# Row-scaled recurrence step on one core: tiles of four rows in three slots instead of two rows in four, with a new order on VectorE and in the last stores

## The edit

Tiles have four rows for each partition (32 KB in one run), and there are three slots and 32 tiles. VectorE does a tile's dots and shifts, dot and shift in turn, ahead of the mixes of the tile before it. `products` has one row in place of two, and each dot waits for the one before. alphas and bias are staged in the last slot's initial buffer, each in 16 parts with gaps between them, so that this buffer's first load waits until TensorE has spread bias. At the end, the X of the last two tiles is loaded ahead of their initial; the last initial comes in five pieces (three of a row, two of half a row), and the store of the last tile but one is issued by SyncE, behind the last loads.

```diff
-ROWS = 2
-SLOTS = 4
-PIECES = 2
+ROWS = 4
+SLOTS = 3
+SPRAY = 16
+PAD = 4
...
+    PREV, LAST = TILES - 2, TILES - 1
+    PIECES = [(r, 0, D) for r in range(ROWS - 1)] + [(ROWS - 1, 0, D // 2), (ROWS - 1, D // 2, D // 2)]
...
-        products = sbuf("products", [PARTITIONS, ROWS, D])
-        alphas_row = sbuf("alphas_row", [1, D])
-        bias_row = sbuf("bias_row", [1, D])
+        products = sbuf("products", [PARTITIONS, D])
+        staging = init_tiles[0:1, SLOTS - 1].rearrange("p r d -> p (r d)")
+        def staged(i):
+            return staging[:, i * STAGED:(i + 1) * STAGED].rearrange("p (a d) -> p a d", a=SPRAY)[:, :, 0:PART]
+        alphas_row, bias_row = staged(0), staged(1)
...
 # SyncE
+            load_x(0, 0)
+            load_init(0, 0)
+            load_x(1, 1)
+            for s in range(2, SLOTS):
+                load_x(s, s)
+                load_init(s - 1, s - 1)
+            sp.wait_ge(bias_spread, BANKS)
+            load_init(SLOTS - 1, SLOTS - 1)
...
+            for n in (PREV, LAST):
+                load_x_again(n // SLOTS, n, n % SLOTS)
+            load_init_again(PREV // SLOTS, PREV, PREV_SLOT)
+            sp.wait_ge(stored[LAST_SLOT], LAST // SLOTS * DMA_DONE)
+            for i, (r, c, w) in enumerate(PIECES):
+                sp.dma_start(init_tiles[:, LAST_SLOT, r, c:c + w],
+                             tile_of(initial, LAST)[:, r, c:c + w]).then_inc(last_init_loaded[i], DMA_DONE)
+            sp.wait_ge(mixes_done, (PREV + 1) * ROWS)
+            sp.dma_start(tile_of(out, PREV), init_tiles[:, PREV_SLOT]).then_inc(stored[PREV_SLOT], DMA_DONE)
...
 # VectorE
+            def dots_and_shifts(k, s):
+                dve.wait_ge(x_loaded[s], k * DMA_DONE + DMA_DONE)
+                for r in range(ROWS):
+                    dot(k * SLOTS + s, s, r)
+                    shift(s, r)
...
-            with dve.Fori(1, PASSES - 1) as n:
-                for s in range(SLOTS):
-                    dots(n, s)
-                    shifts(s)
-                    mixes(n, s)
+            mixes(0, 0)
+            dots_and_shifts(0, 1)
+            with dve.Fori(0, PERIODS) as k:
+                for s in range(1, SLOTS - 1):
+                    dots_and_shifts(k, s + 1)
+                    mixes(k, s)
+                dots_and_shifts(k + 1, 0)
+                mixes(k, SLOTS - 1)
+                dots_and_shifts(k + 1, 1)
+                mixes(k + 1, 0)
+            for n in range(PERIODS * SLOTS + 1, LAST):
+                dots_and_shifts((n + 1) // SLOTS, (n + 1) % SLOTS)
+                mixes(n // SLOTS, n % SLOTS)
+            mix_last()
```

More of the change, by code:

```diff
@@ L36, in rec_scale_program @@
     BANKS = D // BANK
-    assert B % TILE_ROWS == 0 and D % BANK == 0 and D % PIECES == 0 and TILES % SLOTS == 0
+    PREV, LAST = TILES - 2, TILES - 1
+    PREV_SLOT, LAST_SLOT = PREV % SLOTS, LAST % SLOTS
+    assert B % TILE_ROWS == 0 and D % BANK == 0 and D % SPRAY == 0
     assert 2 * BANKS <= 8
-    PASSES = TILES // SLOTS
+    PIECES = [(r, 0, D) for r in range(ROWS - 1)] + [(ROWS - 1, 0, D // 2), (ROWS - 1, D // 2, D // 2)]
     with ExitStack() as ctx:
@@ L62, in rec_scale_program @@
         init_loaded = [sem(f"init_loaded{s}") for s in range(SLOTS)]
-        last_init_loaded = [sem(f"last_init_loaded{i}") for i in range(ROWS * PIECES)]
+        last_init_loaded = [sem(f"last_init_loaded{i}") for i in range(len(PIECES))]
+        stored = [sem(f"stored{s}") for s in range(SLOTS)]
         last_stored = sem("last_stored")
-        last_mixes_done = sem("last_mixes_done")
-        stored = [sem(f"stored{s}") for s in range(SLOTS)]
         dots_done = sem("dots_done")
@@ L69, in rec_scale_program, with tile_of, bank_of_row @@
         mixes_done = sem("mixes_done")
[L71 to L80, removed]
+        last_mixes_done = sem("last_mixes_done")
+        def tile_of(dram, n):
+            return dram[bass.ds(n * TILE_ROWS, TILE_ROWS), :].rearrange("(p r) d -> p r d", p=PARTITIONS)
+        def bank_of_row(row, b):
+            parts = BANK // PART
+            return row[:, b * parts:(b + 1) * parts, :]
         block = ctx.enter_context(nc.Block())
@@ L85, in _ @@
         def _(sp):
[L86 to L94, removed]
-            for s in range(SLOTS):
-                sp.dma_start(x_tiles[:, s], tile_of(X, s * TILE_ROWS)).then_inc(x_loaded[s], DMA_DONE)
-                sp.dma_start(init_tiles[:, s], tile_of(initial, s * TILE_ROWS)).then_inc(init_loaded[s], DMA_DONE)
@@ L100, in _, with load_x @@
-            with sp.Fori(1, PASSES - 1) as n:
-                for s in range(SLOTS):
[L102 to L113, removed]
+            def load_x(n, s):
+                sp.dma_start(x_tiles[:, s], tile_of(X, n)).then_inc(x_loaded[s], DMA_DONE)
@@ new lines, in load_init, with load_x_again, load_init_again @@
+            def load_init(n, s):
+                sp.dma_start(init_tiles[:, s], tile_of(initial, n)).then_inc(init_loaded[s], DMA_DONE)
+            def load_x_again(k, n, s):
+                sp.wait_ge(mixes_done, k * (SLOTS * ROWS) + (s + 1 - SLOTS) * ROWS)
+                load_x(n, s)
+            def load_init_again(k, n, s):
+                sp.wait_ge(stored[s], k * DMA_DONE)
+                load_init(n, s)
+            load_x(0, 0)
+            load_init(0, 0)
+            load_x(1, 1)
@@ new lines, in _ @@
+            for s in range(2, SLOTS):
[3 more added lines that the diff above has]
+            load_init(SLOTS - 1, SLOTS - 1)
+            LOADS = PREV // SLOTS
+            with sp.Fori(1, LOADS) as k:
+                for s in range(SLOTS):
+                    load_x_again(k, k * SLOTS + s, s)
+                    load_init_again(k, k * SLOTS + s, s)
+            for n in range(LOADS * SLOTS, PREV):
+                load_x_again(n // SLOTS, n, n % SLOTS)
+                load_init_again(n // SLOTS, n, n % SLOTS)
@@ L120, in _ @@
             for b in range(BANKS):
-                cols = slice(b * BANK, (b + 1) * BANK)
-                nc.tensor.matmul(alphas_all[:, cols], ones[:], alphas_row[:, cols],
+                nc.tensor.matmul(alphas_all[:, b * BANK:(b + 1) * BANK], ones[:], bank_of_row(alphas_row, b),
                                  start=True, stop=True).then_inc(alphas_spread, 1)
@@ L125, in _ @@
             for b in range(BANKS):
-                cols = slice(b * BANK, (b + 1) * BANK)
-                nc.tensor.matmul(bias_all[:, cols], ones[:], bias_row[:, cols],
+                nc.tensor.matmul(bias_all[:, b * BANK:(b + 1) * BANK], ones[:], bank_of_row(bias_row, b),
                                  start=True, stop=True).then_inc(bias_spread, 1)
@@ L131, in _, with dot, shift, mixes @@
         def _(dve):
-            def dots(n, s):
-                dve.wait_ge(x_loaded[s], n * DMA_DONE + DMA_DONE)
-                for r in range(ROWS):
[L135 to L140, removed]
-                for r in range(ROWS):
[L142 to L150, removed]
+            def dot(n, s, r):
+                if not isinstance(n, int) or n or r:
+                    dve.wait_ge(dots_done, n * ROWS + r)
+                nc.vector.tensor_tensor_reduce(
+                    out=products[:], in0=x_tiles[:, s, r], in1=alphas_all[:], scale=1.0,
+                    scalar=0.0, op0=ALU.mult, op1=ALU.add,
+                    accum_out=scales[:, s, r:r + 1]).then_inc(dots_done, 1)
+            def shift(s, r):
+                nc.vector.tensor_tensor(x_tiles[:, s, r], x_tiles[:, s, r], bias_all[:],
+                                        ALU.add).then_inc(shifts_done, 1)
+            def dots_and_shifts(k, s):
+                dve.wait_ge(x_loaded[s], k * DMA_DONE + DMA_DONE)
+                for r in range(ROWS):
+                    dot(k * SLOTS + s, s, r)
+                    shift(s, r)
+            def mixes(k, s):
+                dve.wait_ge(dots_done, (k * SLOTS + s) * ROWS + ROWS)
+                dve.wait_ge(shifts_done, (k * SLOTS + s) * ROWS + ROWS)
+                dve.wait_ge(init_loaded[s], k * DMA_DONE + DMA_DONE)
+                for r in range(ROWS):
                     nc.vector.scalar_tensor_tensor(
@@ L158, in mix_last @@
                 dve.wait_ge(shifts_done, TILES * ROWS)
[L159 to L165, removed]
+                for i, (r, c, w) in enumerate(PIECES):
+                    dve.wait_ge(last_init_loaded[i], DMA_DONE)
+                    nc.vector.scalar_tensor_tensor(
+                        out=init_tiles[:, LAST_SLOT, r, c:c + w], in0=init_tiles[:, LAST_SLOT, r, c:c + w],
+                        scalar=scales[:, LAST_SLOT, r:r + 1], in1=x_tiles[:, LAST_SLOT, r, c:c + w],
+                        op0=ALU.mult, op1=ALU.add).then_inc(last_mixes_done, 1)
@@ L167, in _ @@
             nc.vector.memset(ones[:], 1.0).then_inc(ones_ready, 1)
             dve.wait_ge(alphas_spread, BANKS)
-            dots(0, 0)
+            dve.wait_ge(x_loaded[0], DMA_DONE)
+            for r in range(ROWS):
+                dot(0, 0, r)
```

(39 more changed lines are left out.)

2 lines of the change are left out of this document (added).

## What the kernel has to compute

```python
B, D = (16384, 2048)                 # all float32
def rec(initial, X, alphas, bias):   # initial, X: (B, D); alphas: (D, 1); bias: (D,)
    scale = X @ alphas               # one dot product for each row
    return initial * scale + X + bias
```

## The kernel as it stood

| what | value |
|---|---|
| median of three runs | 943.84 us |
| the profiled execution: span; its own time is one of the three runs (943.83 to 944.17) | 942.2 us |
| VectorE busy | 859.3 us, 91% |
| TensorE busy | 14.0 us, 1% |
| bytes read, written | 268.45 MB, 134.22 MB |
| mean rate over the span | 427 GB/s |
| queue of the loads, of the stores | 66.8%, 33.3% of 16 DMA engines |

### One profiled run, no edit

One profiled execution on the slowest core, in us unless ns is written; L12 is line 12 of the kernel. 1 busy time (PEld: TensorE's weight loads), 2 busy tenths in 40 slices (PEclk: granted clock), 3 DMA queues, 4 the chain that ended last, 5 costly groups with the idle time before them and its releaser, 6 DMA issues. The chain is left out here.

```text
span 942.2 us, 1529 instructions
## 1 busy us (share of the span) xinstructions
PE 14.0 (1%) x16; PEld 5.2 (1%) x16; DVE 859.3 (91%) x515; POOL 0.2 (0%) x4
## 2 busy tenths in 40 slices
PE   5000000000000000000000000000000000000000
PEld 2000000000000000000000000000000000000000
DVE  4999999989989998899999988989889898898997
POOL 0000000000000000000000000000000000000000
DMA  9999999999999999999999999999999999999998
GB/s 383 425 429 432 433 430 431 431 434 429 431 431 434 427 433 431 431 430 431 433 430 431 431 431 431 429 433 430 431 431 432 430 431 432 430 432 431 431 431 344
DMA packets 28517, 402.69 MB, mean 427 GB/s; under 512 B 3170, under 2 KB 3170, under 8 KB 4194
## 3 DMA queue, kind: packets, MB, share of 16 engines
q1 hardware_dynamic: 18864, 268.44, 66.8%
q10 hardware_dynamic: 9652, 134.24, 33.3%
HBM read 268.45 MB, written 134.22 MB: 427 GB/s over the span
## 5 line engine op out<-in xcount | busy, mean ns | idle before, releaser
L135 DVE CUSTOM_DVE_ANT_0 products<-x_tiles,alphas_all 128x2048 f32<-128x2048 f32 x128 | 287.6, 2284 | 76.3 <-DMA x_tiles<-in_r_X_dram 66.6
L151 DVE SCALAR_TENSOR_TENSOR init_tiles<-init_tiles,scales,x_tiles 128x2048 f32<-128x2048 f32 x126 | 290.2, 2343 | 0.0
L142 DVE TENSOR_TENSOR x_tiles<-x_tiles,bias_all 128x2048 f32<-128x2048 f32 x128 | 286.6, 2280 | 2.3 <-PE bias_all L127 2.3
L135 DVE DVE_READ_ACCUMULATOR2_ANT scales<- 128x1 f32 x128 | 10.5, 82 | 0.0
L122 PE MATMUL alphas_all<-alphas_row,ones 1*128 1x512 f32 x8 | 7.2, 1072 | 3.5 <-DMA alphas_row<-in_L_rec_alphas_dram 3.5
L127 PE MATMUL bias_all<-bias_row,ones 1*128 1x512 f32 x8 | 7.0, 1056 | 0.0
L162 DVE SCALAR_TENSOR_TENSOR init_tiles<-init_tiles,scales,x_tiles 128x1024 f32<-128x1024 f32 x4 | 4.9, 1279 | 0.1
L127 PEld LDWEIGHTS bias_all<-bias_row,ones 1*128 1x128 f32 x8 | 2.7, 333 | 4.2 <-issue 4.2
L122 PEld LDWEIGHTS alphas_all<-alphas_row,ones 1*128 1x128 f32 x8 | 2.5, 327 | 6.6 <-issue 6.6
L167 DVE MEMSET ones<- 1x128 f32 x1 | 0.2, 165 | 0.8 <-PEq L229 0.8
L229 POOL MEMSET const-bfloat16-1.0<- 128x1 bf16 x1 | 0.1, 102 | 0.0
## 6 DMA issues: line engine op xcount, KB each, us to landing
x_tiles<-in_r_X_dram SPq DMA_DIRECT2D x64, 2048.0 KB, 44.8
init_tiles<-in_r_initial_dram SPq DMA_DIRECT2D x63, 2048.0 KB, 38.4
out_dram<-init_tiles ACTq DMA_DIRECT2D x63, 2048.0 KB, 13.7
init_tiles<-in_r_initial_dram SPq DMA_DIRECT2D x4, 512.0 KB, 35.9
out_dram<-init_tiles ACTq DMA_DIRECT2D x4, 512.0 KB, 2.8
alphas_row<-in_L_rec_alphas_dram ACTq DMA_DIRECT2D x1, 8.0 KB
bias_row<-in_L_rec_bias_dram ACTq DMA_DIRECT2D x1, 8.0 KB
```

The costliest lines, as they stand in the source:

```text
L135: nc.vector.tensor_tensor_reduce(out=products[:, r], in0=x_tiles[:, s, r], in1=alphas_all[:], scale=1.0, scalar=0.0, op0=ALU.mult, op1=ALU ...
L142: nc.vector.tensor_tensor(x_tiles[:, s, r], x_tiles[:, s, r], bias_all[:], ALU.add).then_inc(shifts_done, 1)
L151: nc.vector.scalar_tensor_tensor(out=init_tiles[:, s, r], in0=init_tiles[:, s, r], scalar=scales[:, s, r:r + 1], in1=x_tiles[:, s, r], op0 ...
```

## Timing with the edit

Run time went up by 1.8%.

The changed kernel took 961.36 us (median of four runs, 957.88 to 961.98) against 944.0 us before: a ratio of 1.0176, 95% interval 1.0164 to 1.0189, so 17 us slower. Ratios are worked out from all comparable runs, so their last digits can differ from the quotient of two medians. The prediction was 944.4 us in a range of 937.5 to 952. The profiled execution took 961.1 us, with a span of 959.3 us, 17.1 us more than before.

What follows compares the result with a forecast made beforehand. The prediction took the DMA engines to bound the kernel. From 943.84 us it took 4 for the rate and added 4.5 for the end, about 944.4 us, range 937.5 to 952.

Steps and rivals of the forecast that it cites:

- What bounds the kernel: Whole kernel: the DMA engines bound it, 402.7 MB at about 431 GB/s being 934 us of the 942.2.
- VectorE's new order is off the path: Each tile: VectorE waits about 1.2 us for X, so its new order and extra waits between dots cost nothing.
- Only the rate and the two ends can move the time: Whole kernel: only the DMA rate, the start and the end can change the time; the middle got no term.
- several us: Middle, slow side: three slots leave fewer loads queued, and small gaps in each of 32 tiles could add this much.
- The rate of longer runs, -4 us: DMA stream: twice the run length halves the data packets, saving about 4 us, or 6.5 us at 434 GB/s.
- The start, little change: First tile: enough loads are queued to cover VectorE's longer first tile, so the start changes little.
- The end, +4.5 us: Last two tiles: the new end loses 7.1 us where the old one lost 2.7, so about 4.5 us more.

## Afterwards

### Why the prediction was wrong

**The main cause.** The changed kernel is 17.4 us slower because its load queue runs thin in nearly every tile, and dry twice (near 111 and 882 us). VectorE does the next tile's dots and shifts (17.6 us) ahead of the mixes, so a slot's X buffer comes free a tile later, and its store starts a tile later, which initial's next load waits for. With only three slots, one load is then in flight when that load of initial is issued, and 2.6 MB of loads are still to be moved, where the kernel before had 8.7 MB (medians). With the changed order, slots and end kept, but stores and loads of initial issued in two halves of two rows, so that half of initial is queued some 10 us earlier, the kernel took 947.5 us in place of 961.36, and the middle ran at 432 GB/s again.

**What bounds the kernel: right.** The DMA engines move 402.7 MB at about 431 GB/s, 934 of 942.2 us.

**The step that failed: VectorE's new order is off the path, and "Only the rate and the two ends can move the time".** The argument was that VectorE waits for X in each tile. That is true, and it shows only that VectorE's speed doesn't matter; its order sets when buffers come free. The prediction had the number in hand (X issued 44.8 us before it landed, three of the old periods) and left the middle at zero in the sum, with "several us" as a side risk. The trace after has 15.7 us of stretched packets, nearly all of them of loads, for 2.1 before, and two gaps of together 4.7 us. The missing term was thus +18 us (13.6 and 4.7).

**Neither the order nor the three slots alone.** In the kernel before with its four slots and only the new order, the time was 946.95 us, and the middle kept its 431 GB/s. With the mixes put back in the changed kernel, three slots of four rows held 433 GB/s from 144 to 912 us. With two rows in six slots and the new order it was 945.79 us; with two rows in three slots 1010.81 us. The last two have the same short runs, so the length of the packets isn't to blame either. The loads still to be moved just before each load of initial is issued (median from 150 to 840 us, worked out from issues and packets) go with the stretched packets:

```
kernel                                                      loads left   stretched
before                                                         8.7 MB      2.1 us
before, new order                                              4.5         2.2
changed                                                        2.6        15.7
changed, in halves of two rows                                 4.9         3.9
changed, two rows in six slots                                12.8         2.3
changed, two rows in three slots                               1.0        50.7
changed, mixes put back                                        9.2         3.2
changed, mixes put back, last dots ahead                       8.6         7.9
changed, mixes put back, last loads in the old order          10.3         2.4
```

Of these kernels, the two under 4 MB are those with 15 us and more. The 7.9 us at 8.6 MB stand against a simple rule.

**The rate of longer runs, -4 us: right.** A packet of 32 KB took 1213 ns for 1222 of two of 16 KB, and where the queue was full the stream went at 432 to 433 GB/s for 431: at 433, 402.7 MB take 930 us, 4.2 less than 934.2.

**The start, little change: right.** In the first 96 us the changed kernel moved 418 GB/s in the mean, the kernel before 417. The first gap, at 104 to 116 us, comes after it; with the mixes put back and the same start the DMA share from 96 to 120 us was 1.00.

**The end, +4.5 us: its chain right, its cost too high.** 75.1 us passed from the X of the last tile but one to the end, for 75.3 predicted. By the packet records the DMA engines stood idle 5.9 us of them, for 7.1 predicted, and 3.7 us of the last 17.3 us of the kernel before, for 2.7 predicted; so the end cost some 2 us more than the old one. Just ahead of this stretch the new order of the last loads has its part in the second gap, which the prediction didn't count. The sum of the span then reads: -4.2 for the rate, +13.6 for stretched packets, +4.7 for the gaps, and the rest of the 17.1 us, 3.0, for the start and the end.

**What isn't shown.** Why a load packet takes up to 2.8 us for 1.2, most often in the first 4 us after a load is issued (10.8 of the 12.1 us between 50 and 869 us), the trace doesn't say. The three kernels with the mixes put back and full queues each spread over some 9 us from run to run (943.76 to 953.03 with the old order of the last loads), and one such profile had 7.9 us of stretched packets, on both queues. So a full queue removes most of them, and not always all. Of the 17.4 us, the run in halves leaves 3.5, mostly in the ends, and no run separates those.

The Trainium skill, "DMA: Bandwidth & Descriptors", section "Queues, rings and completion order", says that each DMA engine takes turns between the queues that have work. The traces agree: a store of 4 MB, 9.7 us of data at 431 GB/s, took 23.9 us while loads were queued. By that, a load that waits for a store's landing waits for the loads that share the engines with it.

### What to carry to other kernels

In a kernel bound by DMA, count for each queue how much is still in it when the next transfer is issued, before and after the change. The time from issue to landing in periods of a tile is a first look (3.1 periods before, 1.1 after), but not the whole: in halves of two rows X's lead stayed at 31.2 us, initial came earlier, and the rate was back. An order of the computing engine that looks free because the engine waits anyway can hold a buffer one tile longer, and with few large tiles that takes most of the queue's reserve (8.7 to 2.6 MB here). A store, and the load that waits for it, can be cut in parts to start the load sooner; cut along rows, not along partitions.

### What the runs showed of the hardware

- DMA engines can be fully busy and slow: from 480 to 840 us the share was 1.00 at 423 to 426 GB/s, because single load packets took up to 2.8 us in place of 1213 ns. The share of busy time doesn't show a thin queue; the rate does.
- Transfers over 64 partitions in place of 128, for initial and the stores alone, brought the whole kernel from 961.36 to 1385.99 us. The DMA share was 1.00 and 0.99 in the middle of the profiled run, at 263 to 270 GB/s.
- One packet of 32 KB took 1213 ns and one of 16 KB 611 ns: doubling the run saves 0.7% of the packet time and no more.
- The timed runs of kernels with tiles of four rows and the mixes put back spread by 1%, and those of the kernel before by 0.1%.
